# Value products of an attention kernel one slot behind, in 128 columns, with two alternating banks

## The diff under test

Value products follow one slot behind instead of one group: those of slot s - 1 run behind the second and the fourth unit of slot s, four key tiles each, with 128 columns per matmul. `pt` shrinks to two slots. The product of a group gathers in bank 6 or 7 in turn, and its turned row sums go through the other one. Turning the row sums, the scaling of the product, its split and the output projections come four units sooner (the row sums three); the projection of tiles 4 and 5 moves from behind the loop into the last slot, and the projection of tile 6 from between the two halves of the last products to behind them.

```diff
+PV_TILES = ((), range(0, TH), (), range(TH, T))
+LAST_PV_TILES = (range(0, TH), range(TH, T), (), ())
+FIRST_OUT = LAST_SLOT - 4
-OUT_BANK = (COLS, COLS, SUMS, 3, 4)
+OUT_BANK = (SUMS, COLS, SUMS, 3, 4)
+def group_bank(g):
+    return (SUMS, COLS)[g % 2]
...
-            [("pt", [P, 2, HPG, T, GQ], F32), ("nr", [P, NRING, N], F32)],
+            [("pt", [P, 2, HPG, T, P], F32), ("_pad", [P, HPG * T * GQ], F32), ("nr", [P, NRING, N], F32)],
...
+        def wait_outputs(eng, s):
+            g, qi = divmod(s, QT)
+            eng.wait_ge(*((pv_done, 1 + g + 1) if qi == QT - 1 else (turned_a, (s + 2) * HPG + 1)))
...
 # GpSimd
             for g in range(LAST):
-                if g >= 2:
-                    split_out(g - 2)
+                if g >= 1:
+                    split_out(g - 1)
                 reciprocals(g, slice(g * UPG, (g + 1) * UPG), slice(0, QT))
                 if g == 0:
                     split_wo()
+                if g >= LAST - 2:
+                    deviation_out(g - LAST + 2)
+                    normalise_out(g - LAST + 2)
...
 # TensorE
+            def outputs(s, tiles):
+                g, qi = divmod(s, QT)
                 for t in tiles:
+                    if t == 0:
+                        pe.wait_ge(pt_a, 1 + (s + 1) * HPG)
+                        pe.wait_ge(pt_b, 1 + (s + 1) * HPG)
+                        if qi == 0:
+                            pe.wait_ge(o_ready, 1 + g - 1)
+                            pe.wait_ge(rT_ready, 1 + g)
+                    for j in range(HPG):
+                        h = unit(s * HPG)[1] * HPG + j
+                        last = mm(PS[j * HD:(j + 1) * HD, group_bank(g), qi * P:(qi + 1) * P],
+                                  vs[:, t, h * HD:(h + 1) * HD], pt[:, s % 2, j, t, :],
+                                  start=(t == 0), stop=(t == T - 1))
+                    if t == T - 1 and (qi == QT - 1 or g == LAST):
+                        last.then_inc(pv_done, 1)
...
             def turn_rowsums(g):
                 pe.wait_ge(rexp_ready, g + 1)
-                pe.wait_ge(rT_ready, 1 + g)
+                pe.wait_ge(o_ready, 1 + g)
+                if g > GROUPS // 2:
+                    pe.wait_ge(wo_drained, 1 + g - GROUPS // 2)
...
             for u in range(UNITS):
-                g, r = divmod(u, UPG)
+                s, j = divmod(u, HPG)
                 turn(u)
-                if g >= LAST - 1 and r == 2:
-                    project_out(g - LAST + 1)
+                if s >= FIRST_OUT and (s - FIRST_OUT) % 2 == 0 and j == 2:
+                    project_out((s - FIRST_OUT) // 2)
                 if u + 3 < UNITS:
                     score(u + 3)
-                if g >= 1 and r == (3 if g == LAST else 4):
...
-                    turn_rowsums(g - 1)
-                if 1 <= g < LAST and r % PV_BATCH == PV_BATCH - 1:
-                    for t in range(r + 1 - PV_BATCH, r + 1):
-                        outputs(g - 1, t)
-                if g == LAST:
-                    for t in ((0, 1), (2, 3), (4,), (5,), (6, 7), (), (), ())[r]:
-                        outputs(g - 1, t)
-                    last_outputs(0, ((), (), (), (), (), (0, 1), (2, 3, 4), (5, 6, 7))[r])
-            project_out(2)
+                if s >= 2 and s % 2 == 0 and j == 1:
+                    turn_rowsums(s // 2 - 1)
+                if s >= 1:
+                    outputs(s - 1, (LAST_PV_TILES if s == LAST_SLOT else PV_TILES)[j])
             turn_last_rowsums(0)
-            last_outputs(1, range(TH))
+            last_outputs(range(TH))
             turn_last_rowsums(1)
+            last_outputs(range(TH, T))
             project_out(3)
-            last_outputs(1, range(TH, T))
             project_out(4)
...
 # VectorE
             for u in range(UNITS):
...
-                if r == 0 and 2 <= g < LAST:
-                    group_out(g - 2)
+                if s >= 3 and s % 2 == 1 and j == 0:
+                    group_out((s - 3) // 2)
...
+                n, k = divmod(s - FIRST_OUT, 2)
+                if n >= 0:
+                    if k == 0 and j == 3:
                         residual_out(n)
...
-            residual_out(2)
             last_group_out(0)
             residual_moments(2)
             residual_norm(3)
             last_group_out(1)
             normalise_out(2)
             residual_norm(4)
             normalise_out(3)
             normalise_out(4)
```

More of the change, by code:

```diff
@@ L50 @@
 SUMS, COLS = 6, 7
-PV_BATCH = 2
 LAST = GROUPS - 1
+LAST_SLOT = UNITS // HPG - 1
+PV_TILES = ((), range(0, TH), (), range(TH, T))
+LAST_PV_TILES = (range(0, TH), range(TH, T), (), ())
+FIRST_OUT = LAST_SLOT - 4
 OUT_TILES = ((0, 2), (2, 4), (4, 6), (6, 7), (7, 8))
-OUT_BANK = (COLS, COLS, SUMS, 3, 4)
+OUT_BANK = (SUMS, COLS, SUMS, 3, 4)
 HALF_BANK = (COLS, 2)
@@ L191, in build @@
             [("sq", [P, SQ, HALF], F32)])
-        pt, nr, rel, xT, v0l, k1, G, _, x1Tb = overlay(
+        pt, _, nr, rel, xT, v0l, k1, G, _, x1Tb = overlay(
             2 * HPG * T * GQ + NRING * N,
-            [("pt", [P, 2, HPG, T, GQ], F32), ("nr", [P, NRING, N], F32)],
+            [("pt", [P, 2, HPG, T, P], F32), ("_pad", [P, HPG * T * GQ], F32), ("nr", [P, NRING, N], F32)],
             [("rel", [P, 2, T, HALF], F32R),
@@ L229, in build @@
         rT = k0[:, 1, 0:GQ]
-        w0, w1in = [pt[:, 0, k, 0:6].rearrange("p (w c) d -> p w c d", c=C) for k in range(2)]
+        w0, w1in = [pt[:, k].rearrange("p j t q -> p (j t q)")[:, 0:3 * C * D]
+                    .rearrange("p (w c d) -> p w c d", w=3, c=C) for k in range(2)]
         passed = sem("passed")
@@ L503, in split_out @@
                 pool.tensor_tensor(lo, o, hi, ALU.subtract).then_inc(o_cut, 1)
-            for g in range(LAST):
-                if g >= 2:
-                    split_out(g - 2)
-                reciprocals(g, slice(g * UPG, (g + 1) * UPG), slice(0, QT))
-                if g == 0:
-                    split_wo()
             def normalise_out(n):
@@ L516, in normalise_out @@
                                        ALU.subtract, ALU.mult).then_inc(y_pool, 1)
-            deviation_out(0)
-            split_out(LAST - 2)
-            normalise_out(0)
+            for g in range(LAST):
+                if g >= 1:
+                    split_out(g - 1)
+                reciprocals(g, slice(g * UPG, (g + 1) * UPG), slice(0, QT))
+                if g == 0:
+                    split_wo()
+                if g >= LAST - 2:
+                    deviation_out(g - LAST + 2)
+                    normalise_out(g - LAST + 2)
             reciprocals(LAST, slice(LAST * UPG, LAST * UPG + HPG), slice(0, 1))
             split_out(LAST - 1)
-            for n in range(1, len(OUT_TILES)):
+            for n in range(2, len(OUT_TILES)):
                 deviation_out(n)
-                if n == 1:
-                    normalise_out(n)
         @block.tensor
@@ L719, in turn, with last_outputs @@
                     last.then_inc(turned, 1)
[L721 to L736, removed]
+            def outputs(s, tiles):
+                g, qi = divmod(s, QT)
                 for t in tiles:
-                    units = LAST * UPG + (qi + 1) * HPG
                     if t == 0:
[L742 to L748, removed]
+                        pe.wait_ge(pt_a, 1 + (s + 1) * HPG)
[10 more added lines that the diff above has]
+                        last.then_inc(pv_done, 1)
+            def last_outputs(tiles):
+                qi = QT - 1
+                for t in tiles:
+                    if t == 0:
+                        pe.wait_ge(pt_a, 1 + UNITS)
+                        pe.wait_ge(pt_b, UNITS)
+                        pe.wait_ge(masked, UNITS)
+                    if t == TH:
+                        pe.wait_ge(pt_b, 1 + UNITS)
                     for j in range(HPG):
@@ L751, in last_outputs @@
                         last = mm(PS[j * HD:(j + 1) * HD, HALF_BANK[qi], 0:P], vs[:, t, h * HD:(h + 1) * HD],
-                                  pt[:, LAST % 2, j, t, qi * P:(qi + 1) * P], start=(t == 0), stop=(t == T - 1))
+                                  pt[:, LAST_SLOT % 2, j, t, :], start=(t == 0), stop=(t == T - 1))
                     if t == T - 1:
@@ L758, in turn_rowsums @@
                 pe.wait_ge(rexp_ready, g + 1)
-                pe.wait_ge(rT_ready, 1 + g)
+                pe.wait_ge(o_ready, 1 + g)
+                if g > GROUPS // 2:
+                    pe.wait_ge(wo_drained, 1 + g - GROUPS // 2)
                 for qi in range(QT):
-                    last = nc.tensor.transpose(PS[:, COLS, qi * P:(qi + 1) * P],
+                    last = nc.tensor.transpose(PS[:, group_bank(g + 1), qi * P:(qi + 1) * P],
                                                rexp[:, qi].rearrange("p j d -> p (j d)"), ident[:])
@@ L803, in _ @@
             for u in range(UNITS):
-                g, r = divmod(u, UPG)
+                s, j = divmod(u, HPG)
                 turn(u)
-                if g >= LAST - 1 and r == 2:
```

(61 more changed lines are left out.)

## The program it belongs to

```python
# layer 0
rel = adj.T * ((x @ Wq.T) @ (x @ Wk.T).T)
x = layernorm(x + (rel / norm(rel, axis=2)) @ (x @ Wv.T))
# layer 1, per head
q, k, v = x @ Wq + bq, x @ Wk + bk, x @ Wv + bv
scores = q @ k.T / sqrt(32) + (1 - adj) * -1e9
attn = softmax(scores, axis=-1)
out = (attn @ v) @ Wo + bo
x = layernorm(x + out)
```

## Where the time went without the edit

| | |
|---|---|
| median of 3 runs | 231.91 us |
| the profiled execution's own time | 232.43 us |
| its span (slowest core; the eight: 229.1 to 230.6) | 230.6 us |
| granted TensorE clock, the eight cores | 0.995 to 0.999 |
| TensorE (matmul) busy | 220.7 us, 96% |
| VectorE busy | 175.6 us, 76% |
| ScalarE busy | 158.0 us, 68% |
| GpSimd busy | 72.0 us, 31% |
| share of TensorE in the chain that ended last | 82% |

### One profiled run, no edit

How to read it: one execution, slowest core, us unless ns; L and a number is a source line. 1 busy time by engine, 2 the same in 40 slices (tenths; PEclk the granted TensorE clock), 3 DMA queues, 4 the chain that set the end, 5 groups by cost and what they waited for, 6 DMA issues and landing times.

```text
span 230.6 us, 4786 instructions; the slowest of 8 cores (229.1 to 230.6 us)
## 1 busy us (share of the span) xinstructions
PE 220.7 (96%) x1802; PEld 171.2 (74%) x1802; DVE 175.6 (76%) x322; ACT 158.0 (68%) x277; POOL 72.0 (31%) x91
## 2 busy tenths in 40 slices
PE   7998999999999999989999999999999999999991
PEld 7987889986999886666767676766667677667780
DVE  2159970689716759999899889898898988986864
ACT  4256884057731328999988989889889887876610
POOL 8100781088412900023031031230310310570352
PEclk9999999999999999999999999999999999999998
DMA  6897970000044325951010010110110100010012
GB/s 134 258 277 220 320 252 3 0 0 0 3 102 102 73 68 136 206 119 44 1 48 23 18 43 12 28 41 3 41 31 0 52 19 0 3 45 3 3 45 92
DMA packets 14214, 16.56 MB, mean 72 GB/s; under 512 B 2928, under 2 KB 10608, under 8 KB 14192
## 3 DMA queue, kind: packets, MB, share of 16 engines
q1 hardware_dynamic: 14192, 16.26, 25.7%
HBM read 8.39 MB, written 1.05 MB: 41 GB/s over the span
## 4 chain that ended last, share of the span: by engine, by line
PE 82%; DMA 5%; DVE 5%; ACT 3%; SPq 2%; issue 1%; POOL 0%; POOLq 0%; DVEq 0%
PE PS L717 26%; PE PS L550 22%; PE PS L731 12%; PE PS L705 12%; DMA pt<-in_L_gnn_Wv 5%; PE PS L655 4%; PE PS L751 2%; ACT nr L924 2%; PE PS L575 1%; SPq L364 1%; DVE PS L1030 1%; PE PS L616 1%; PE PS L761 1%; ACT pt L954 1%; SPq L373 1%
## 5 line engine op out<-in xcount | busy, mean ns | idle before, releaser
L1122 DVE CUSTOM_DVE_ANT_0 nr<-PS,negmask 128x1024 f32<-128x1024 f32 x64 | 77.9, 1218 | 3.7 <-PE PS L705 2.1
L924 ACT ACTIVATE nr<-nr,least 128x1024 f32<-128x1024 f32 x64 | 73.5, 1148 | 3.9 <-DVE least L1122 3.1
L717 PEld LDWEIGHTS PS<-ident,nr 128*128 128x128 f32 x512 | 54.9, 141 | 24.5 <-issue 18.7
L717 PE MATMUL PS<-ident,nr 128*128 128x128 f32 x512 | 69.8, 279 | 2.0 <-ACT pt L954 1.1
L1207 DVE COPY pt<-PS 128x512 f32<-128x512 f32 x56 | 38.6, 689 | 10.1 <-PE PS L717 9.7
L954 ACT ACTIVATE pt<-PS 128x512 f32<-128x512 f32 x64 | 38.0, 593 | 11.8 <-PE PS L717 10.7
L705 PE MATMUL PS<-KS,QS 128*128 128x512 f32 x128 | 45.1, 433 | 0.0
L484 POOL TENSOR_TENSOR rrow<-rowsum,minus 128x8 f32<-128x8 f32 (+1 forms) x8 | 12.5, 1564 | 77.4 <-ACT nr L924 77.4
L731 PE MATMUL PS<-pt,vs 128*32 128x256 f32 x448 | 30.2, 385 | 0.0
L550 PE MATMUL PS<-v0h,rel 128*128 128x256 f32 x128 | 23.8, 284 | 0.0
L550 PE MATMUL PS<-G,xT 128*128 128x512 f32 x96 | 22.5, 392 | 0.6 <-DVE G L980 0.6
(11 more groups left out here) (103 smaller groups left out, 264.7 us busy)
## 6 DMA issues: line engine op xcount, KB each, us to landing
negmask<-in_adj SPq DMA_DIRECT2D x4, 1024.0 KB, 14.6
KS<-k SPq DMA_DIRECT2D x16, 128.0 KB
KS<-k SPq DMA_DIRECT2D x24, 64.0 KB, 2.0
QS<-QO SPq DMA_DIRECT2D x48, 32.0 KB, 1.9
xTin<-in_xT SPq DMA_DIRECT2D x4, 256.0 KB, 6.7
xs<-in_x SPq DMA_DIRECT2D x1, 1024.0 KB, 14.0
QS<-qlo SPq DMA_DIRECT2D x24, 32.0 KB, 1.8
out<-x SPq DMA_DIRECT2D x3, 256.0 KB, 2.3
```

What stands on the lines that cost most here:

```text
L717: last = nc.tensor.transpose(PS[:, 4 + k, i * P:(i + 1) * P], nr[:, u % NRING, t * P:(t + 1) * P], ident[:])
L924: act.activation(nr[:, u % NRING], nr[:, u % NRING], ACT.Exp, bias=least[:, u:u + 1], scale=-1.0, accum_out=rowsum[:, u:u + 1]).then_inc(p ...
L1122: v.tensor_tensor_reduce(out=nr[:, u % NRING], in0=PS[:, k:k + 2].rearrange("p k n -> p (k n)"), in1=negmask[:, q0 // P + qi], scale=1.0, ...
```

## Measured

Run time went up by 0.66%.

The changed kernel takes 233.98 us (median of 9 runs) against 232.34 us (9 runs); the ratio is 1.0066, 95% interval 1.0039 to 1.0094. It is slower by 0.7%, some 1.6 us.

The account below looks back on a forecast made before the run. TensorE, working without a gap, was taken to set the loop's pace. A gain of 0.9 us in the first group and a loss of 1.0, perhaps 0.2 more, at the end cancel: 231.8 us, within 230.2 and 233.4.

Parts of the forecast that it names:

- the 1% which the prediction held likeliest: Whole kernel: time within 1% of before, chance 0.75; faster by over 1% 0.12, slower by over 1% 0.13.
- The batches of value products cost the same: Attention loop: 16 matmuls of 256 columns take 1.00 us, 32 of 128 take 1.01; four batches per group before and after.
- One slot's products move into the first group, a gain of 0.9 us: First group's second slot: takes two batches, 8.06 us in place of 6.95; 2.0 saved late, 1.1 paid early.
- The pace used, 4.03 us for two units: Full stretch of the loop: TensorE, without a gap, takes 4.03 us for two units with one batch of value products.
- The end loses 1.0 us, and perhaps 0.2 for the last copies: After the last products: 2.3 us to the closing matmuls, before 0.55, less 0.8 no longer ahead; uncovered copy wait perhaps 0.2.
- No wait inside the loop should appear.: Attention loop: the moved value products, row sums and projections were to bring no new wait.
- The strongest way to slower: Each group: row-sum turning or third projection waits for GpSimd, 0.4 us seven times, 234.8 us; slower by over 1% 0.13.

## Review

### Why the prediction was wrong

The forecast was 231.8 us within 230.2 and 233.4, in effect no change; measured were 233.98 against 232.34, slower by 0.7%. That is within the 1% which the prediction held likeliest, and 0.6 us above its range. About 0.4 us of the distance to the forecast is the base: three runs of the kernel before had given 231.91, nine gave 232.34. The rest is cost inside the loop that the sum did not have.

The main cause is TensorE's order of work in the loop: a full group (eight units without a projection) takes 16.14 us in place of 15.87, about 1.6 us over six groups, while the earlier start of the products gains 0.9. Most of it, 0.17 us per group, is the place of the small transposes of the row sums. The measure is the stretch from the first turning to the closing matmuls, the last two of the last projection, which grew from 135.51 to 137.16 us: of these 1.65 us, 0.55 came back with the small transposes behind the third unit of a slot (four units), 0.9 with them behind the first. The other cost is the place of the projection of tile 6 at the end, which the prediction had foreseen: with it put back between the two halves of the last value products, 1.1 to 1.2 came back. That is the larger single saving, but the forecast had this cost, and the gain nearly covers it. With the transposes behind the third unit and the projection back, the kernel was level with the one before (135.47 against 135.51). No run has them behind the first unit and the projection back; the two savings together would give about 135.1, an estimate.

**The batches of value products cost the same.** Nearly right. The prediction set 32 matmuls of 128 columns equal to 16 of 256 (1.01 and 1.00 us). That hundredth of a microsecond is real: the kernel before with 128 columns alone needed 15.91 instead of 15.87 us per group, 0.2 us in all.

**One slot's products move into the first group, a gain of 0.9 us.** Right in size, in part by luck. The prediction took 2.0 us saved less 1.1 paid in the second slot. That slot grew by 1.57 us, not 1.1, since TensorE's wait of 0.58 us for a copy stands ahead of the first batch there and stays. With 2.0 us more done that gains 0.45. The next group, which the prediction did not look at, gains as much: in the kernel before it took 16.32 us, 0.45 more than the groups behind it, and in the changed kernel it is like the others (16.14). The pace used, 4.03 us for two units, was read near the end of the loop; in a full group it is 15.87 / 4 = 3.97.

**The end loses 1.0 us, and perhaps 0.2 for the last copies.** Right in kind, and close. The projection of tile 6 follows both halves, VectorE treats it before it makes the last normalisation, and TensorE stands still for 1.17 us. The prediction had 2.3 us from the last products to the closing matmuls; the chain shows 2.51, as the projection takes 1.0 us there and not 0.8. The wait for the last copies is the 0.2 of the forecast: from the small transpose ahead of the first half to that half are 0.41 us (220.96 to 221.37) against 0.21 in the kernel before (221.26 to 221.47). In the chain of the changed kernel a copy stands there:

```profile
220.25 0.45 PE PS L729 x4
220.70 0.02 issue
220.72 0.61 ACT pt L958
221.33 0.04 issue
221.37 1.08 PE PS L765 x32
```

**"No wait inside the loop should appear."** This is the step that failed. The sum put the cost of the loop's full groups at nothing, since the batches cost the same and no wait was foreseen. Each of them became 0.27 us longer, 1.6 us in all, and that ate the gain of 0.9 and more. The strongest way to slower that was named was a wait for GpSimd; GpSimd had its row sums ready 2.4 us before they could have been turned even at the earliest place tried (the line is GpSimd's last step for a group in the changed kernel, done at 120.34; the transposes behind the first unit could begin at about 122.8):

```profile
119.94 0.40 POOL L501 COPY k<-rrow 128x256 f32<-128x256 f32 x1 [0.17 <-POOL rrow L498]
```

What cost most of the time was TensorE's own order. The transposes of the row sums went from a place between scores and a turning, where they lengthen a group by only 0.05 to 0.11 us, to one between scores and value products, where they cost all of their 0.22: in the kernel before, with only that place changed, the step from the scores to the value products grew from 0.64 to 0.86 us, a group from 15.87 to 15.98 and the whole by 0.52 us. The step from the transposes to the next matmul shows it in the weight loads. Timeline of the weight loads before:

```profile
161.00 0.30 PEld L705 LDWEIGHTS PS<-KS,QS 128*128 128x128 f32 x2
161.34 0.37 PEld L761 LDWEIGHTS PS<-ident,k 128*128 128x128 f32 x2
161.68 0.90 PEld L717 LDWEIGHTS PS<-ident,nr 128*128 128x128 f32 x8
162.55 0.30 PEld L705 LDWEIGHTS PS<-KS,QS 128*128 128x128 f32 x2
163.22 0.59 PEld L731 LDWEIGHTS PS<-pt,vs 128*32 128x32 f32 x16 [0.36 <-issue]
```

And after:

```profile
107.91 0.38 PEld L777 LDWEIGHTS PS<-ident,k 128*128 128x128 f32 x2
108.45 0.81 PEld L746 LDWEIGHTS PS<-pt,vs 128*32 128x32 f32 x32 [0.17 <-issue]
```

Before, the turning's weights began to load at 161.68, ahead of its first matmul (161.79). After, the value product's first load began at 108.45, with the first matmul and not ahead of it, after an idle 0.17 us. The step from the transposes to what follows is 0.22 us ahead of a turning and 0.31 ahead of a value batch. The Trainium skill, "TensorEngine Tiling (Array Packing)", section "Key Properties", says that changing the tiling mode, and not just the tile, drains TensorE. The trace agrees as far as the load of the 32-column strips in these lines does not run ahead of the full-width matmuls; the drain itself is not seen in the records. The number of such changes per group is the same in both kernels, so it is the pairing that changed, not their count.

The sentence is not quite true of waits either. The timeline prints none, but the second turning of a group takes 0.87 us to the next scores in place of 0.82, and the 0.05 lies at its fifth transpose, 0.159 us behind the fourth and 0.109 before. VectorE's copy of the unit before ends at 139.41, and the load for the fifth transpose begins 0.05 us later, where in every other turning it runs 0.1 us ahead of its matmul. Timeline of the changed kernel, the copy and the last four loads of the turning:

```profile
138.72 0.69 DVE L1209 COPY pt<-PS 128x512 f32<-128x512 f32 x1 [0.43 <-PE PS L729]
139.46 0.42 PEld L729 LDWEIGHTS PS<-ident,nr 128*128 128x128 f32 x4
```

Step by step, the 0.27 us of a group are 0.22 for the small transposes in their new place, less 0.04 that they had cost in the old one, 0.04 for the 128 columns and 0.05 for this wait. Why the copy ends later against TensorE than in the kernel before was not taken apart.

The parts add up to more than was measured: 1.6 for six groups, 1.2 and 0.2 at the end, less 0.9, is 2.1, against 1.65. The difference lies in the last group. From its first turning to the closing matmuls it took 23.83 us before and 21.38 after, 2.45 less, with two batches (2.0) and one projection (1.4) less in it: a loss of 1.0 and not of 1.4. The kernel before has its value products there in ten pieces that take 8.3 us, the changed kernel in six that take 6.1, which is 2.2 less for two batches of 1.0; the remaining 0.2 was not taken apart.

### What to carry to other kernels

When an engine has no gap, price a moved instruction at its new neighbours: take the step from the instruction ahead to the one behind with and without it, in the trace, instead of its duration, and look for waits too short to be printed. A stretch filled early is a gain only as far as the order of the rest stays as cheap, and at the end the thing to look for is what an in-order engine treats first: here a projection that used to run beside other work came to stand alone on the path.

### What the runs showed of the hardware

Two 128-column transposes lengthened the step from the scores to a value batch in column strips by 0.22 us, and cost less in front of a turning: the changed kernel's group of eight units was 0.11 us shorter with them behind the third unit of a slot and 0.17 shorter with them behind the first. Part of that is a wait they let pass: the turning behind them no longer stood 0.05 us at its fifth transpose for VectorE's copy. Doubling the number of value matmuls in column strips at half the columns, on the other hand, cost 0.01 us per batch of 32, although the weight loads' busy time rose from 171.2 to 180.0 us in the run that changed this alone.
